# Joint entropies of an attention layer: where the softmaxes of a pair of heads are split and turned

## The edit

The queries stage also turns its softmaxes (8 transposes and 2 evictions per trip of 4 tiles), so that `A.softT` holds channels on partitions and tokens along the free dimension, for all heads. The entropies split it into `high` and `low` by rows of 1024 tokens for all heads at once: the first batch on ScalarE and VectorE, the others on GpSimd. For each unit (a pair of heads and a batch, 16 in all) SyncE's queue copies the parts from SBUF to SBUF into one of two buffers, 16 transfers of 16 partitions x 1024 (64 KB) each. The steps of the products, logarithms and sums stay as they were, 16 to a unit.

```diff
+        A.softT = [soft[:, :, :].rearrange("p t d -> p (t d)").rearrange("p (b n) -> p b n", b=BATCH) for soft in A.soft]
...
# band_queries, TensorE
+            def turn_softs(j):
+                pe.wait_ge(s.soft_ready, j + 1)
+                wait(pe, s.soft_kept, at(j, 2, 0))
+                for m in range(2):
+                    for t in range(GROUP):
+                        last = nc.tensor.transpose(soft_ps[m][:, t * P:(t + 1) * P], soft[m][:, t, :], c.ident[:, :])
+                    last.then_inc(s.soft_full, 1)
+
             def trip(j, p):
                 if not (isinstance(j, int) and j == TRIPS - 1):
                     products(j + 1, 1 - p)
+                turn_softs(j)
                 turn_units(j)
...
# band_queries, ScalarE, after the two evictions of the units
+                for m in range(2):
+                    act.wait_ge(s.soft_full, at(j, 2, m + 1))
+                    nc.scalar.copy(A.softT[m][:, :, bass.ds(j * GROUP * SEG, GROUP * SEG)].rearrange("p b (t n) -> p t b n", n=SEG),
+                                   soft_ps[m][:, :].rearrange("p (t b n) -> p t b n", b=BATCH, n=SEG)).then_inc(s.soft_kept, 1)
...
# band_queries, VectorE
+                wait(dve, s.soft_full, at(j, 2, 0))
                 for m in range(2):
-                    last = nc.vector.tensor_tensor(heads(A.soft[m][:, bass.ds(j * GROUP, GROUP), :]), heads(expd[:, :, m, :]), by_vec(vrec[:, :], m), ALU.mult)
+                    last = nc.vector.tensor_tensor(heads(soft[m][:, :, :]), heads(expd[:, :, m, :]), by_vec(vrec[:, :], m), ALU.mult)
...
# band_entropies
-    STEPS = BATCH * ROWS * 2
+    STEPS = ROWS * 2
     DEPTH = 4
-    HI, LO = ((0, 1), (0, 2)), ((2, 3), (1, 3))
+    UNITS = GROUPS * BATCH
+    MOVES = 2 * 2 * PARTS
+    LOW = ((0, 0, 1, 1), (0, 1, 0, 1))
...
+        high = [sb(f"high_{n}", [P, BATCH, SEQ], F32R) for n in "qk"]
+        low = [soft.bitcast(F32R) for soft in A.softT]
+        parts = [[sb(f"parts_{n}{i}", [P, SEQ], F32R) for n in "qk"] for i in range(2)]
...
+        @block.sync
+        def _(sp):
+            for u in range(UNITS):
+                g, b = u // BATCH, u % BATCH
+                if u == 0:
+                    sp.wait_ge(s.first_low, 2)
+                elif u < BATCH:
+                    sp.wait_ge(s.rest_low, 2 * u)
+                if u > 1:
+                    sp.wait_ge(s.joint_full, STEPS * (u - 1))
+                for m in range(2):
+                    for a in range(2):
+                        rows = slice((2 * g + a) * B_DH, (2 * g + a + 1) * B_DH)
+                        for k in range(PARTS):
+                            place = (a * PARTS + k) * B_DH
+                            sp.dma_start(parts[u % 2][m][place:place + B_DH, :].bitcast(F32), (high, low)[LOW[m][k]][m][rows, b, :].bitcast(F32)).then_inc(s.moved[u % 2], 16)
...
+        @block.gpsimd
+        def _(pool):
+            for b in range(1, BATCH):
+                for m in range(2):
+                    nc.gpsimd.tensor_copy(high[m][:, b, :], A.softT[m][:, b, :]).then_inc(s.rest_high, 1)
+                for m in range(2):
+                    pool.wait_ge(s.rest_high, 2 * b - 1 + m)
+                    nc.gpsimd.tensor_tensor(low[m][:, b, :], A.softT[m][:, b, :], high[m][:, b, :].bitcast(F32), ALU.subtract).then_inc(s.rest_low, 1)
...
# TensorE: the turning of each pair (for j in range(TURNS)) is gone; for each batch of a pair
+                for b in range(BATCH):
+                    pe.wait_ge(s.moved[b % 2], at(g, 32 * MOVES, 16 * MOVES * (b // 2 + 1)))
+                    for k in range(STEPS):
+                        i, half, step = k // 2, k % 2, b * STEPS + k
+                        wait(pe, s.summed, at(g, BATCH * STEPS, step - DEPTH + 1))
+                        for a in range(2):
+                            rows = slice(64 * a, 64 * (a + 1))
+                            last = nc.tensor.matmul(joint_ps[k % DEPTH][:, a, :], parts[b % 2][0][rows, i * P:(i + 1) * P],
+                                                    parts[b % 2][1][rows, half * 512:(half + 1) * 512], start=True, stop=True)
+                        last.then_inc(s.joint_full, 1)
...
# ScalarE, once, ahead of all steps (the copies high(j) and kept(0, j, ...) of each pair are gone)
+            for m in range(2):
+                nc.scalar.copy(high[m][:, 0, :], A.softT[m][:, 0, :]).then_inc(s.first_high, 1)
...
# VectorE, once, ahead of all steps (low(j) and kept(1, j, ...) of each pair are gone)
+            for m in range(2):
+                dve.wait_ge(s.first_high, m + 1)
+                nc.vector.tensor_tensor(low[m][:, 0, :], A.softT[m][:, 0, :], high[m][:, 0, :].bitcast(F32), ALU.subtract).then_inc(s.first_low, 1)
```

More of the change, by code:

```diff
@@ L1995, in band_queries @@
         square = sb("square", [P, GROUP, 2, P])
+        soft = [sb(f"soft{m}", [P, GROUP, P]) for m in range(2)]
         sumsq, rnorm, vmax, vsum, vrec, root = (sb(n, [P, VECS]) for n in ("sumsq", "rnorm", "vmax", "vsum", "vrec", "root"))
@@ L2001, in band_queries @@
         unit_ps = [ctx.enter_context(nc.psum_tensor(f"bq_unit_ps{m}", [P, 512], F32)) for m in range(2)]
-        s = stage_sems(nc, ctx, "bq", "tmp_ready xq_ready qk_full qk_ready totals squared sum_step root_ready rnorm_ready unit_ready soft_step unit_full unit_kept "
+        soft_ps = [ctx.enter_context(nc.psum_tensor(f"bq_soft_ps{m}", [P, 512], F32)) for m in range(2)]
+        s = stage_sems(nc, ctx, "bq", "tmp_ready xq_ready qk_full qk_ready totals squared sum_step root_ready rnorm_ready unit_ready soft_step unit_full unit_kept soft_full soft_kept "
                                      "shift_ready exp_ready soft_ready marg_step marg_shift marg_exp marg_prob marg_log")
@@ L2151, in band_entropies @@
 def band_entropies(nc, K, A):
-    c = K.c
     GROUPS, PARTS = B_HEADS // 2, 4
-    TURN = 4
-    TURNS = TILES // TURN
     ROWS = SEQ // P
-    STEPS = BATCH * ROWS * 2
+    STEPS = ROWS * 2
     DEPTH = 4
-    HI, LO = ((0, 1), (0, 2)), ((2, 3), (1, 3))
+    UNITS = GROUPS * BATCH
+    MOVES = 2 * 2 * PARTS
+    LOW = ((0, 0, 1, 1), (0, 1, 0, 1))
     with ExitStack() as ctx:
         sb = lambda name, shape, dt=F32: ctx.enter_context(nc.sbuf_tensor(f"be_{name}", shape, dt))
-        parts = [[sb(f"parts_{n}{i}", [P, TURN, 2, PARTS, B_DH], F32R) for n in "qk"] for i in range(2)]
-        partsT = [sb(f"partsT_{n}", [P, BATCH, SEQ], F32R) for n in "qk"]
+        high = [sb(f"high_{n}", [P, BATCH, SEQ], F32R) for n in "qk"]
+        low = [soft.bitcast(F32R) for soft in A.softT]
+        parts = [[sb(f"parts_{n}{i}", [P, SEQ], F32R) for n in "qk"] for i in range(2)]
         logs = [sb(f"logs{i}", [P, 2, 512]) for i in range(DEPTH)]
-        sums = sb("sums", [P, BATCH, 2 * ROWS])
+        sums = sb("sums", [P, BATCH, STEPS])
         entropy = sb("entropy", [P, 4])
@@ L2171, in band_entropies @@
         joint_ps = [ctx.enter_context(nc.psum_tensor(f"be_joint{i}", [P, 2, 512], F32)) for i in range(DEPTH)]
-        s = stage_sems(nc, ctx, "be", "hi_ready parts_ready turned kept_q kept_k joint_full log_ready summed row_summed entropy_step all_full")
+        s = stage_sems(nc, ctx, "be", "first_high first_low rest_high rest_low joint_full log_ready summed row_summed entropy_step all_full", moved=2)
         block = ctx.enter_context(nc.Block())
@@ L2178, in each_group @@
                 one_group(g)
[L2180 to L2187, removed]
+        @block.sync
[14 more added lines that the diff above has]
+                            sp.dma_start(parts[u % 2][m][place:place + B_DH, :].bitcast(F32), (high, low)[LOW[m][k]][m][rows, b, :].bitcast(F32)).then_inc(s.moved[u % 2], 16)
+            for i in range(2):
+                sp.wait_ge(s.moved[i], 16 * MOVES * UNITS // 2)
+        @block.gpsimd
[6 more added lines that the diff above has]
+                    nc.gpsimd.tensor_tensor(low[m][:, b, :], A.softT[m][:, b, :], high[m][:, b, :].bitcast(F32), ALU.subtract).then_inc(s.rest_low, 1)
         @block.tensor
@@ L2216, in _ @@
             each_group(pe, one_group)
             pe.wait_ge(s.row_summed, GROUPS)
-            pe.wait_ge(s.summed, GROUPS * STEPS)
+            pe.wait_ge(s.summed, UNITS * STEPS)
             nc.tensor.matmul(joint_ps[0][:, 0, 0:GROUPS * BATCH], A.ones[:, :], A.joint[:, :], start=True, stop=True).then_inc(s.all_full, 1)
@@ L2223, in one_group @@
             def one_group(g):
[L2224 to L2241, removed]
+                for k in range(BATCH * STEPS):
+                    act.wait_ge(s.joint_full, at(g, BATCH * STEPS, k + 1))
+                    wait(act, s.summed, at(g, BATCH * STEPS, k - DEPTH + 1))
                     nc.scalar.activation(logs[k % DEPTH][:, :, :], joint_ps[k % DEPTH][:, :, :], ACT.Ln, bias=A.tiny[:, :]).then_inc(s.log_ready, 1)
+            for m in range(2):
+                nc.scalar.copy(high[m][:, 0, :], A.softT[m][:, 0, :]).then_inc(s.first_high, 1)
             each_group(act, one_group)
@@ L2248, in one_group @@
```

(11 more changed lines are left out.)

## What the kernel has to compute

```python
Qs = jax.nn.softmax(Q, axis=-1)                       # (4, 8, 1024, 16)
Ks = jax.nn.softmax(K, axis=-1)
joint = jnp.einsum('bhid,bhjd->bhij', Qs, Ks)         # (4, 8, 1024, 1024)
H_joint = -jnp.sum(joint * jnp.log(joint + 1e-10), axis=(-2, -1))
...
S_ent = (H_joint - H_q - H_k).mean(axis=1)
gate = (S_ent > ENT_THRESH)
```

## Baseline

| what | value |
|---|---|
| median of 3 runs | 2839.58 us (2839.02 to 2841.23) |
| the profiled execution | 2842.93 us |
| its span | 2840.8 us |
| VectorE busy | 1985.0 us, 70% |
| TensorE busy (matmul) | 2095.6 us, 74% |
| ScalarE busy | 1418.4 us, 50% |
| GpSimd busy | 1079.2 us, 38% |
| mean granted TensorE clock | 0.816 |

### Its profile

One profiled execution on the slowest core, in us unless ns is written; L12 is line 12 of the kernel. 1 busy time (PEld: TensorE's weight loads), 2 busy tenths in 40 slices (PEclk: granted clock), 3 DMA queues, 4 the chain that ended last, 5 costly groups with the idle time before them and its releaser, 6 DMA issues. The chain is left out here.

```text
span 2840.8 us, 87273 instructions
## 1 busy us (share of the span) xinstructions
PE 2095.6 (74%) x35326; PEld 1682.5 (59%) x35326; DVE 1985.0 (70%) x4767; ACT 1418.4 (50%) x2385; POOL 1079.2 (38%) x873
## 2 busy tenths in 40 slices
PE   3687599999999997679398947656666545558894
PEld 2576478888888876568278946433222233336794
DVE  5787577777777775779664433889999966757443
ACT  1555234444444442447364522468988754436452
POOL 3656334455554442556365621000000122206563
PEclk7789699999999998679699975765555577868997
DMA  4132200000000000023413220000000000012324
GB/s 109 45 103 83 80 2 0 0 0 0 0 0 0 0 0 3 31 83 93 147 45 91 73 88 0 0 0 1 1 0 0 0 1 1 0 36 70 88 77 114
DMA packets 95266, 104.00 MB, mean 37 GB/s; under 512 B 18936, under 2 KB 81000, under 8 KB 94464
## 3 DMA queue, kind: packets, MB, share of 16 engines
q1 hardware_dynamic: 74416, 64.12, 8.3%
q0 software_dynamic: 18176, 37.79, 3.9%
q10 hardware_dynamic: 2512, 0.02, 0.0%
HBM read 60.00 MB, written 46.20 MB: 37 GB/s over the span
## 5 line engine op out<-in xcount | busy, mean ns | idle before, releaser
L2472 POOL TENSOR_TENSOR bw_kT<-b_knT,b_head_of 128x768 f32<-128x768 f32 x40 | 58.5, 1494 | 650.7 <-SPq L2295 493.6
L2269 DVE CUSTOM_DVE_ANT_0 be_logs<-be_joint,be_logs 128x1024 f32<-128x1024 f32 x256 | 293.3, 1220 | 7.5 <-ACT be_logs L2242 7.5
L2242 ACT ACTIVATE be_logs<-be_joint,b_tiny 128x1024 f32<-128x1024 f32 x256 | 281.0, 1117 | 10.0 <-PE be_joint L2212 3.4
L2212 PE MATMUL be_joint<-be_partsT_k,be_partsT_q 64*128 64x512 f32 x512 | 195.4, 767 | 93.4 <-DVE be_sums L2269 89.9
L405 POOL DMA_INDIRECT d_pairs<-s_y_tile,s_x_tiles x156 | 178.6, 1145 | 119.4 <-DVE s_y_tile L1293 94.9
L1600 POOL TENSOR_TENSOR m_roped_q<-m_raw_q,m_cos 128x1024 f32<-128x1024 f32 x32 | 75.9, 2373 | 371.7 <-ACT m_raw_q L1536 371.7
L2212 PEld LDWEIGHTS be_joint<-be_partsT_k,be_partsT_q 64*128 64x128 f32 x512 | 72.0, 278 | 215.8 <-DVE be_sums L2269 211.3
L405 POOL DMA_INDIRECT d_pairs<-g_y_tile,g_x_tiles x156 | 153.9, 986 | 97.5 <-ACT g_y_tile L828 73.1
L332 POOL DMA_INDIRECT d_rows<-g_xn,g_slot x128 | 131.7, 1029 | 80.0 <-DVE g_slot L323 43.6
L332 POOL DMA_INDIRECT d_rows<-s_xn,s_slot x128 | 128.9, 1007 | 73.6 <-DVE s_slot L323 37.3
L1142 PE MATMUL s_ps_y<-s_down,s_a_tile 128*128 x1248 | 151.8, 275 | 0.0
(11 more groups left out here) (464 smaller groups left out, 6338.4 us busy)
## 6 DMA issues: line engine op xcount, KB each, us to landing
g_x_tiles<-d_rows SPq DMA_DIRECT2D x78, 132.0 KB, 2.1
s_x_tiles<-d_rows SPq DMA_DIRECT2D x78, 132.0 KB, 2.1
d_rows<-d_rows SPq DMA_DIRECT2D x32, 132.0 KB
g_shared<-d_pairs SPq DMA_DIRECT2D x8, 512.0 KB, 7.4
g_xn<-d_pairs SPq DMA_DIRECT2D x8, 512.0 KB, 7.5
s_up_raw<-L_ffn_We SPq DMA_DIRECT2D x16, 256.0 KB, 5.3
s_down<-L_ffn_We SPq DMA_DIRECT2D x16, 256.0 KB, 5.8
s_up_raw<-d_pairs SPq DMA_DIRECT2D x8, 512.0 KB, 7.5
```

The lines of the kernel that those rows point to most:

```text
L2212: last = nc.tensor.matmul(joint_ps[k % DEPTH][:, a, :], partsT[0][rows, b, i * P:(i + 1) * P], partsT[1][rows, b, half * 512:(half + 1) * ...
L2242: nc.scalar.activation(logs[k % DEPTH][:, :, :], joint_ps[k % DEPTH][:, :, :], ACT.Ln, bias=A.tiny[:, :]).then_inc(s.log_ready, 1)
L2269: nc.vector.tensor_tensor_reduce(out=flat, in0=joint_ps[k % DEPTH][:, :, :].rearrange("p a j -> p (a j)"), in1=flat, scale=1.0, scalar=0.0 ...
L2472: last = nc.gpsimd.tensor_tensor(kT[:, h, :, :], A.knT[:, bass.ds(j * GROUP, KEYS), :], A.head_of[:, h:h + 1].unsqueeze(2).broadcast_to([P ...
```

## On the chip

Change in run time: -1.8%.

The changed kernel takes 2787.56 us (median of 4 runs, 2784.68 to 2790.22) against 2839.3 us for the kernel before (4 runs, 2835.86 to 2841.23). The ratio is 0.9819, with a 95% interval of 0.9802 to 0.9836: 51.7 us less. The profiled execution took 2785.44 us and its span is 2783.6 us.

The account below looks back on a forecast made before the run. VectorE's multiply-and-sum (293.3 us) was taken to bound the entropy stage; with start-up, sums and boundaries it becomes 312 to 320 us instead of 370, 48 to 56 us off the kernel: 2787 us, range 2780 to 2808.

Parts of the forecast that it names:

- VectorE sets the time of the steps: Entropy stage: VectorE's multiply-and-sum paces the 256 steps at 293.3 us; ScalarE's logarithm hides behind it.
- the preparation of a pair: Entropy stage, four times: splitting, turning and evicting a pair's softmaxes takes about 18 us without steps, VectorE two thirds busy.
- The moves fit behind the steps: Entropy loop: the next unit's 16 moves (8 us issue, 2.1 us landing) fit in 18.3 us of steps.
- The forecast's way to a slower kernel: Entropy loop: 16-partition moves overlap with nothing, 23.2 us per unit, kernel 2866 us; slower by over 0.2% had chance 0.07.
- Copy and subtraction ahead of the first moves: Start of the entropy stage: copy and subtraction before the first moves take about 3.5 us.
- a slowing of VectorE by GpSimd: Start of the entropy stage: GpSimd, splitting the other three batches, may slow VectorE by a few us.
- The first pair and the queries stage: Before first step: 3.5 us copy/subtraction, 8 to 16 issue, 2 landing, 2 product/logarithm; queries stage 1.5 us longer.
- The sum: Whole entropy stage: its terms give 312 to 320 us instead of 370, taking 48 to 56 us off the end.

## Review

### Why the prediction was right, and where its terms were off

**The main cause.** The gain is the three gaps between pairs of heads in which VectorE ran no multiply-and-sum: 57.5 us together before (19.5, 19.0 and 19.0), 2.0 us after. Two things closed them. The data of the next unit (16 steps, a quarter of a pair) are moved while VectorE works on the present one: when the moves of a new pair were made to wait for the end of the old pair, with all else as in the changed kernel, three waits of 10.0 us came back and the kernel took 2817.7 us instead of 2787.6. And splitting and turning are no longer between the pairs: with the moves exposed in that way the kernel was still about 22 us faster than the kernel before.

**VectorE sets the time of the steps** (forecast: 293.3 us of multiply-and-sum stay). It measured 293.3 us again, and the 256 steps run from 1896.89 to 2192.2 us, 295.3 us with three sums between. For the preparation of a pair the forecast read about 18 us; up to the first step it was 19.0 to 19.5 us, as that stretch had left out the first product and logarithm.

**The moves fit behind the steps** (forecast: 8 us of issue and 2 us of landing against 18.3 us of steps). They fit, with 10.1 and 2.3 us. Here the size was off: 0.5 us per issue was read from another transfer, and these take 0.63 us each. With every move cut in two, the issue of a unit took 20.3 us, VectorE waited 1.95 us at each of 15 units and 9.7 us more at the start, and the kernel took 2828.66 us. So the number of moves can use up the gain: with 32 to a unit the kernel was still 0.5% faster than before, where 16 make it 1.8%, and no run went further. The forecast's way to a slower kernel, transfers of a few partitions that overlap with nothing, did not happen; in the changed kernel 16 moves of 64 KB are issued in 10.1 us though each needs 2.3 us to land, so several are in flight.

**Copy and subtraction ahead of the first moves** (forecast: 3.5 us). This term was mis-sized: it measured 6.4 us, because VectorE's two subtractions took 2.02 and 3.35 us beside GpSimd's work. With GpSimd held back until they were done they took 1.22 us each and the term was 3.5 us. The forecast had named a slowing of VectorE by GpSimd "by a few us at the start", but put it outside the sum. The Trainium skill, page "SBUF — State Buffer", section "Who interferes with whom", says that a VectorE instruction with two SBUF inputs contends with a GpSimd instruction that reads SBUF, and that one with at most one SBUF input, outside certain fast modes, does not. Both halves agree with the trace: the subtractions (two SBUF inputs) slowed down, and the multiply-and-sum (one input from PSUM, one from SBUF) took at most 1225 ns in the whole stage. In the changed kernel GpSimd's work reaches only 1.5 us into the steps; with GpSimd held back it reached 5.9 us into them, and the longest multiply-and-sum was again 1225 ns.

**The first pair and the queries stage** (forecast: 15.5 to 23.5 us to the first step, by its terms, and 1.5 us for the extra turning). The first step comes 20.2 us after the stage begins, 19.5 before; the queries stage is 1.5 us longer.

**The sum** (forecast: a stage of 312 to 320 us instead of 370, and 48 to 56 us off the end). From the first instruction to the last sum the stage takes 315.6 us (1876.66 to 2192.2), and the kernel gained 51.7 us. The two off terms, 2.1 us on the issue and 2.9 us on the subtractions, lay inside the forecast's width for the first one (8 to 16 us). The terms as listed add up to 310.8 to 319.8 us, so the 312 was 1 us high at its lower end. That the time came out within 1 us of the 2787 us forecast is luck: the two terms were 5 us too small together, and the measured gain itself is only known to about 5 us.

What stays open: whether holding GpSimd back shortens the whole kernel by the 3 us that its timeline shows; one run cannot tell. Open is also how much of the 24.5 us that the kernel before gained without VectorE's subtractions came from TensorE's clock, which was higher in its gaps.

### What to carry to other kernels

Where a bottleneck engine alternates between steps and preparation, measure each gap from its last step to its next one and add them up; the engine's busy share inside the gap misleads, since with VectorE's subtractions taken out 12.8 of 19.5 us of gap remained. Here the preparation went to a queue and an engine that were otherwise idle in this stage, a unit's issue (10.1 us) was shorter than its steps (18.3 us), and the three gaps shrank from 57.5 us to 2.0 us. For moves such as these count transfers, not bytes: 16 moves took 10.1 us to issue and 32 of half the size 20.3 us.

### What the runs showed of the hardware

Issuing a move of 16 partitions from SBUF to SBUF cost SyncE 0.63 us, whether each partition's row was 4 KB or 2 KB, and it landed 2.3 or 2.0 us after its issue. VectorE's subtraction over 128x1024 took 1.22 us alone and 2.02 and 3.35 us beside GpSimd's work, whose subtractions in turn took 3.31 us instead of 2.34.
